# Decoder layer on one core: the last expert layer's down projection as three fp32r products of split operands, one stage later in the order

## What was changed

Only the layer of 8 experts is touched. The down weights and the hidden values `hh` are split too: ScalarE casts them to fp32r (`dh`, `hH`), GpSimd subtracts (`dl`, `hL`). The y step becomes hH*dh + hH*dl + hL*dh, 24 fp32r matmuls of 256 columns where 8 fp32 matmuls were. The weights of the next expert are split at k = 1. The order becomes g1, g2, g3, y0, g0 of the next expert, y1 (`apart_steps`), and the load of the down weights waits for their split instead of for the products that read them.

```diff
+    dh, dl = ([sb(f"{n}{q}", [P, KT, F], f32r) for q in range(2)] for n in ("dh", "dl"))
+    hH, hL = ([sb(f"{n}{r}", [P, KT, HALF], f32r) for r in range(2)] for n in ("hH", "hL"))
...
+    def apart_steps(e, q, run, last=False, between=None):
+        for kind, k in (("g", 1), ("g", 2), ("g", 3), ("y", 0)):
+            run(kind, k, e, q)
+        if between:
+            between()
+        if not last:
+            run("g", 0, e + 1, 1 - q)
+        run("y", 1, e, q)
...
-                steps(j * 2 + q, q, run, end, between)
+                apart_steps(j * 2 + q, q, run, end, between)
...
-                    sp.wait_ge(y2m[1], j * 4 + (q + 1) * 2)
+                    sp.wait_ge(d_low[q], j + 1)
                     apart(sp)
                     load(down, wd_in, j * 2 + (2 + q), q)
...
                         nc.scalar.activation(sg[k % 2][:, :], PG[k % 2][:, :], ACT.Silu).then_inc(sgd[k % 2], 1)
+                        if sems is X2:
+                            act.wait_ge(hd[k % 2], e * 2 + k // 2 + 1)
+                            nc.scalar.copy(hH[k // 2][:, k % 2, :], hh[k // 2][:, k % 2, :]).then_inc(hh_high[k % 2], 1)
+                            if k == 1 and not (isinstance(e, int) and e == E2 - 1):
+                                act.wait_ge(wd_in[1 - q], (e + q) * 8 + 16)
+                                nc.scalar.copy(dh[1 - q][:, :, :], wd[1 - q][:, :, :]).then_inc(d_high[1 - q], 1)
...
             split(0, 0)
+            act.wait_ge(wd_in[0], 16)
+            nc.scalar.copy(dh[0][:, :, :], wd[0][:, :, :]).then_inc(d_high[0], 1)
...
-            pair = third(lambda *step: None, split=split)
+            def down_low(q, count):
+                pool.wait_ge(d_high[q], count)
+                nc.gpsimd.tensor_tensor(dl[q][:, :, :], wd[q][:, :, :], dh[q][:, :, :], ALU.subtract).then_inc(d_low[q], 1)
+            def half_of(e, q):
+                return (e + q) // 2 + 1
+            def hidden_low(kind, k, e, q):
+                if kind == "g":
+                    pool.wait_ge(hh_high[k % 2], e * 2 + k // 2 + 1)
+                    nc.gpsimd.tensor_tensor(hL[k // 2][:, k % 2, :], hh[k // 2][:, k % 2, :], hH[k // 2][:, k % 2, :],
+                                            ALU.subtract).then_inc(hh_low[k % 2], 1)
+                    if k == 1 and not (isinstance(e, int) and e == E2 - 1):
+                        down_low(1 - q, half_of(e, q))
+            down_low(0, 1)
+            pair = third(hidden_low, split=split)
...
-                            pe.wait_ge(wd_in[q], (e - q) * 8 + 16)
+                            pe.wait_ge(d_low[q], (e - q) // 2 + 1)
                         for r in range(2):
-                            pe.wait_ge(hd[r], e * 2 + k + 1)
+                            pe.wait_ge(hh_low[r] if sems is X2 else hd[r], e * 2 + k + 1)
                         for r in range(2):
                             pe.wait_ge(ya[r], e * 2 + k + 1)
                             for n_ in range(2):
+                                if sems is X2:
+                                    t = r * 2 + n_
+                                    terms = [(x_, w, ft) for x_, w in ((hH, dh), (hH, dl), (hL, dh)) for ft in range(KT)]
+                                    for m, (x_, w, ft) in enumerate(terms):
+                                        last = nc.tensor.matmul(PY[r][:, n_ * D:(n_ + 1) * D],
+                                                                x_[k][:, ft, t * P:(t + 1) * P], w[q][:, ft, :],
+                                                                start=(m == 0), stop=(m == len(terms) - 1))
+                                    continue
```

More of the change, by code:

```diff
@@ L1112, in experts @@
     gu2, sg2, h2, y2m, ya2 = two("gu2_mm"), two("sg2_done"), two("h2_done"), two("y2_mm"), two("y2_acc")
+    hh_high, hh_low = two("hh_high"), two("hh_low")
+    d_high, d_low = two("d_high"), two("d_low")
     r_mm, re_done, rt_chain = sem("r_mm"), sem("re_done"), sem("rt_chain")
```

## The program it belongs to

```python
def _L0_ffn_ref(x, Wr, Wg, Wu, Wd):        # x (4,256,256), Wg/Wu (8,256,256), Wd (8,256,256)
    probs = jax.nn.softmax(x @ Wr, axis=-1)
    topk_w, topk_idx = jax.lax.top_k(probs, K)          # K = 2
    topk_w = topk_w / jnp.sum(topk_w, axis=-1, keepdims=True)
    output = jnp.zeros_like(x)
    for i in range(E):                                   # E = 8
        sel = topk_idx == i
        w_i = jnp.sum(topk_w * sel.astype(x.dtype), axis=-1, keepdims=True)
        h = jax.nn.silu(x @ Wg[i]) * (x @ Wu[i])
        e_out = h @ Wd[i]
        output = output + w_i * e_out
    return output
...
x = _layernorm(x + _L0_attn_ref(...), axis=-1)
x = _layernorm(x + _L0_xattn_ref(x, itok, ctx, ctx, ctx), axis=-1)
x = _layernorm(x + _L0_ffn_ref(x, Wr, Wg, Wu, Wd), axis=-1)
```

## The kernel as it stood

| | |
|---|---|
| time, median of 3 runs | 1337.94 us (1336.92 to 1338.77) |
| profiled execution: its time, span | 1337.08 us, 1335.1 us |
| TensorE busy, whole span | 1253.4 us (94%), granted clock 0.978 of 2.4 GHz |
| layer of 8 experts, its products | about 1180 to 1321 us |
| 1190 to 1250 us: TensorE / VectorE / ScalarE / GpSimd busy | 60.0 / 21.2 / 10.8 / 7.5 us, clock 1.00 |
| 1250 to 1318 us: the same | 68.0 / 24.2 / 12.6 / 7.6 us, clock 1.00 |
| 1318 to 1335 us: the same | 7.0 / 9.7 / 2.5 / 0 us, clock 0.87 |
| 1190 to 1318 us: SiLU `sg` (128x512), mean | 597 ns |
| 1190 to 1318 us: product `hh` (128x512), mean | 688 ns |
| 1190 to 1318 us: accumulation `acc` (128x256), mean | 480 ns |
| 1190 to 1318 us: casts `gh`, `uh` (128x512), mean | 610, 620 ns |

### One profiled run, no edit

The page is one execution under the profiler, slowest core; times in us unless marked ns, Lnnn a source line. Parts: engine busy times, 40 slices in busy tenths (PEclk is TensorE's granted clock), DMA queues, the critical chain, the costliest instruction groups (busy, mean ns, idle before and its releaser), DMA issues. The chain is left out here.

```text
span 1335.1 us, 30075 instructions
## 1 busy us (share of the span) xinstructions
PE 1253.4 (94%) x10092; PEld 956.5 (72%) x10092; DVE 1019.5 (76%) x2157; ACT 951.5 (71%) x1759; POOL 576.6 (43%) x686
## 2 busy tenths in 40 slices
PE   3679999999999999999999999999999878989996
PEld 2246777777777777777777777777777767778885
DVE  6657888888888888888888888888888755553334
ACT  1479898888898888888888989888888623231211
POOL 3254555554555545564546555555455321011110
PEclk8789999999999999999999999999999998979999
DMA  3110101010101011020101010101010002001100
GB/s 94 48 37 13 45 22 44 21 43 20 43 20 43 21 42 49 14 63 15 49 16 47 20 43 20 43 20 43 20 43 11 13 4 80 0 16 48 47 31 32
DMA packets 52474, 44.84 MB, mean 34 GB/s; under 512 B 14256, under 2 KB 48048, under 8 KB 52432
## 3 DMA queue, kind: packets, MB, share of 16 engines
q1 hardware_dynamic: 51456, 44.20, 10.9%
q10 hardware_dynamic: 976, 0.10, 0.1%
HBM read 43.11 MB, written 1.18 MB: 33 GB/s over the span
## 5 line engine op out<-in xcount | busy, mean ns | idle before, releaser
L850 DVE SCALAR_TENSOR_TENSOR cv<-PJ,cw,cv 128x510 f32<-128x510 f32 (+2 forms) x384 | 284.9, 743 | 26.1 <-ACT cv L600 18.0
L930 PE MATMUL PJ<-xT,wA 128*128 128x512 f32 x512 | 248.7, 609 | 1.3 <-issue 0.8
L685 ACT CAST both<-PS 128x512 f16<-128x512 f32 x320 | 183.9, 586 | 57.6 <-PE PS L1016 55.2
L867 DVE TENSOR_TENSOR Zn<-PS,lev 128x256 f16<-128x256 f32 x384 | 157.7, 418 | 54.7 <-PE PS L1005 51.6
L930 PEld LDWEIGHTS PJ<-xT,wA 128*128 128x128 f32 x512 | 93.6, 193 | 83.0 <-issue 79.1
L517 POOL TENSOR_TENSOR KQ<-KQ,ln 128x512 f32<-128x512 f32 x64 | 81.5, 1273 | 155.1 <-ACT ln L630 155.1
L830 DVE TENSOR_TENSOR AP<-PJ,Ex 128x512 f32<-128x512 f32 (+1 forms) x256 | 129.5, 548 | 23.6 <-PE PJ L967 19.6
L562 POOL TENSOR_TENSOR W<-y 128x512 f32<-128x512 f32 x64 | 66.7, 1042 | 183.6 <-DVE y L889 183.6
L981 PE MATMUL PJ<-wO,yT 128*128 128x256 f32 x512 | 138.0, 393 | 0.0
L1205 ACT ACTIVATE sg<-PJ 128x512 f32<-128x512 f32 x48 | 28.7, 598 | 142.6 <-PE PS L1415 112.8
L1016 PE MATMUL PS<-both,Zn 128*128 128x64 f16 x1536 | 127.2, 193 | 0.8 <-DVE Zn L867 0.8
(11 more groups left out here) (173 smaller groups left out, 3012.7 us busy)
## 6 DMA issues: line engine op xcount, KB each, us to landing
Gb<-g_rows SPq DMA_DIRECT2D x32, 512.0 KB, 4.6
wA<-in_L_attn_Wqkv SPq DMA_DIRECT2D x64, 128.0 KB, 2.2
wZ<-in_L_attn_Wz SPq DMA_DIRECT2D x16, 256.0 KB, 4.2
wO<-in_L_attn_Wout SPq DMA_DIRECT2D x16, 256.0 KB, 2.7
wg<-in_L_ffn_Wg SPq DMA_DIRECT2D x8, 256.0 KB, 3.0
wu<-in_L_ffn_Wu SPq DMA_DIRECT2D x8, 256.0 KB, 3.4
wd<-in_L_ffn_Wd SPq DMA_DIRECT2D x8, 256.0 KB, 2.7
acc<-in_x SPq DMA_DIRECT2D x2, 512.0 KB, 4.7
```

The costliest lines, as they stand in the source:

```text
L685: nc.scalar.copy(new_columns(both[b], st[1]), PS[b][:, :].rearrange("p (x b w) -> p x b w", x=2, w=1 << st[1])).then_inc(act_step[b], 1)
L850: nc.vector.scalar_tensor_tensor(cv[hf][:, :, s:S], src, cw[:, t, TAPS - 1 - s:TAPS - s], cv[hf][:, :, s:S], ALU.mult, ALU.add).then_inc(p ...
L867: nc.vector.tensor_tensor(parted(Zn[:, b, n - 1, :, :], n, 0), packed(PS[b][:, 0:4 * H], n), mask.to_broadcast((P, 4, H >> n, 1 << n)), AL ...
L930: last = nc.tensor.matmul(PJ[r][:, :], wA[:, k, t, :], xT[:, k, hf * HALF:(hf + 1) * HALF], start=(k == 0), stop=(k == KT - 1))
```

## A guess before measuring

The prediction took TensorE's instruction stream to bound the eight-expert layer; 10.4 us from the projections plus 0.8 us at the end, about 11 us, gave 1338 to 1327 us, with a range of 1322.5 to 1333.

## Measured

The edit saved 0.64% of the run time.

| | before | after |
|---|---|---|
| time, median | 1338.36 us (1336.92 to 1341.29, 4 runs) | 1329.97 us (1329.09 to 1331.5, 4 runs) |
| ratio to before, 95% interval | | 0.9936 (0.9916 to 0.9955) |
| span of the profiled execution | 1335.1 us | 1328.3 us |
| end of the router products to the first final statistics | 141.95 us | 133.25 us |

The change makes the kernel 0.64% faster, about 8.4 us. The last row is worked out from the chains of waits of the two traces: 1322.53 - 1180.58 us before, 1315.73 - 1182.48 us after. This stage holds the changed products, casts and order, and it is 8.7 us shorter; only the split of the first expert's down weights lies in front of it. The spans differ by only 6.8 us because in this execution after, the router products end 1.9 us later.

The account below looks back on a forecast made before the run.

Parts of the forecast that it names:

- TensorE sets the pace of the stage: Eight-expert layer: TensorE is never idle between 1190 and 1318 us at granted clock 1.00, so its own instruction stream bounds it.
- Cost of a product: Down projection: each 256-column product takes 114 to 121 ns, so 24 take 2.8 us instead of 3.45 us.
- The weight load stays hidden: Down projection: a 128x128 weight load needs no more than 110 ns and fits beside each 256-column product.
- The rival of the prediction: Down projection: 188 ns loads that nothing overlaps make it 4.5 us, the kernel 1355 us; chance of slower 0.09.
- Sixteen projections: Eight-expert layer: sixteen down projections on the path each save 0.65 us, 10.4 us in all.
- The end: End of the layer: projection 0 and its accumulation now follow the last gate product, yet about 0.8 us is saved.
- The later place of the projection: New order: 5.5 us of gate and up products before the projection cover the 3.6 us SiLU, product, cast and subtraction chain.

## Looking back

### Why the prediction was right, and which terms were off

The main cause of the measured gain of 8.4 us (1338.36 to 1329.97 us, ratio 0.9936, interval 0.9916 to 0.9955) is the cheaper down projection on TensorE, which is busy without gaps: 24 fp32r products take 2.87 us where 8 fp32 products took 3.45 us. Fifteen projections lie on the path. They took 15 x 3.45 us before and take 14 x 2.87 + 3.11 us after, 8.5 us less. The changed stage, from the end of the router products to the first statistics of the final norm, is 8.7 us shorter in the traces. The order alone, with fp32 products, gave a ratio to the kernel before of 1.0002 (0.9991 to 1.0014); the splitting work and the order together, still with fp32 products, gave 0.9997 (0.9983 to 1.001). Only with the products replaced does the gain appear.

**TensorE sets the pace of the stage: right.** The prediction took this from 60.0 us busy in 60 us at full clock. After the change it is 59.97 of 60, and the 8.5 us saved in the projections came through to the end of the stage.

**Cost of a product: right in kind, a little low.** The prediction gave two ways to carry the 228 ns of a 512-column product to 256 columns: 114 ns if all scales, 121 ns if the 14 ns above the column stream stay. It took 2.8 us for a projection of 24, a value between them; the trace shows 120 ns, 2.87 us for a projection. The second way was right, and the 0.07 us cost 15 x 0.07 = 1.05 us of the forecast.

**The weight load stays hidden: right, and nearly at its limit.** The prediction read from back-to-back fp32 records of 128 columns, 110 ns apart, that a load needs no more than that. These rows bound the load from above only: such a record streams for about 108 ns itself, half of the 216 ns of one of 256 columns. With only 128 of 256 columns computed in the changed kernel and all loads kept, a product still took 110 ns (a projection 2.63 us, where the columns alone would allow about 1.6). So half as many columns buy only 10 ns, and what holds the product at 110 ns, most likely the load, just hides beneath 256 columns. The rival of the prediction, loads of 188 ns that nothing overlaps, would have given projections of 4.5 us; those 188 ns are the recorded length of a load, not the distance between two. The Trainium skill (TensorE: Matmul & The Clock Gate, section LDWEIGHTS) states a load time of columns divided by 1.2, in ns, which is 107 ns for 128 columns; the 110 ns of the run with half the columns, at full clock, agree. On the overlap the Trainium skill (the same page, section The mechanism) has two rules: a load overlaps products in flight only where the row group differs, and a load into the background weight buffer is pulled ahead of products in flight as well. Here all products use all 128 rows, and a 107 ns column stream with a load of about as much recurs every 120 ns and not every 214 ns: the load did overlap, which agrees with the second rule and not with the first, and the measurement decides.

**Sixteen projections: wrong, it is fifteen.** The prediction counted 16 x 0.65 = 10.4 us. The last projection (1322.7 to 1326.2 us before; the table of the kernel before, which ends the layer's products at about 1321 us, leaves it out) runs while VectorE normalises the other half of the tokens and is not on the path, neither before nor after. With 15 the term would have been 9.75 us, and with the measured 2.87 us it is 15 x 0.58 = 8.7.

**The end: wrong in size.** The prediction expected 0.8 us there (its own figures, 1.3 + 3.45 - 2.8 - 1.0, give 0.95), counting the saving on one projection, 0.65 us, a second time. Before, the statistics started 1.26 us after the last gate and up products; now they start 1.0 us after projection 0. That is 0.25 us, and with the new order alone the stage shortened by just 0.27 us.

**Small things left out.** The first projection takes 3.11 us (0.24 us more): its low part leaves GpSimd only at 1194.60 us, behind two subtractions of gate and up weights, and the projection starts 0.25 us after that, so that TensorE, done with its other products at 1194.82, stops for 0.03 us. The first product group behind each projection takes 1.39 instead of 1.37 us (0.3 us in all); 0.2 to 0.3 us came from a slightly earlier full clock at the start of the layer, which is a matter of the single execution. So 8.7 + 0.25 - 0.24 - 0.3 + 0.25 = 8.7 us, the measured difference of the stage, against a forecast of 11.

**The later place of the projection is what lets the gain through: right.** The prediction had the low part of the hidden values ready 3.6 us after its gate and up products, with 5.5 us of other products before its use, and GpSimd busy for 9 us of about 16 per expert. In the trace it took 3.4 us, with 1.9 us to spare (but almost none before the first projection), and GpSimd does 7 subtractions of 1.28 us per expert, 9.0 us of 16.7. With the split products in the old order, where only 2.73 us of products lie between, TensorE stood 13.6 us in all before its projections and the kernel took 1350.65 us, 0.82% more than before. The new order saves nothing measurable by itself; it keeps the chain of SiLU, product, cast and subtraction off the path.

### What to carry to other kernels

Replacing one fp32 product by three fp32r products of split operands pays where TensorE is the bound and the two splitting engines have room: here 3.45 us became 2.87 us for a projection of 512 tokens from 256 to 256 features, a sixth and not the quarter that counting columns alone (24 x 107 ns = 2.57 us) would give. Check the distance from producer to consumer first: the added cast and subtraction lengthened that chain from about 1.3 to 3.4 us, and one more step of other work in between decided between 0.6% faster and 0.8% slower. When a saving is multiplied by a count, take the count from the chain of waits, since the last copy of a step often runs in another engine's shadow.

### What the runs showed of the hardware beyond what was expected

- A projection that starts after TensorE stood idle for 0.7 to 0.9 us takes 3.11 us, the same 24 products back to back behind other products 2.87 us. These added 0.24 us do not depend on the length of the stop: after the 0.03 us in front of the changed kernel's first projection it was 3.11 us too, and with half the columns the first projection took 2.87 us after 0.01 us, the others 2.63. So even a wait of 0.01 to 0.03 us costs about 0.24 us more than its own length. In the stream the first product starts 0.16 us before the last one ahead of it ends (1244.96 against 1245.12 us), which a stop takes away.
- fp32r products of 512 and 256 columns take 227 and 120 ns, so about 13 ns above one column per cycle at 2.4 GHz, where each of the two records of an fp32 product of 256 columns takes 216 ns, 2 ns above two cycles per column. The cause of this difference was not tested.
- With 128 columns an fp32r product takes 110 ns, most likely set by its weight load, while f16 products of 64 columns with 128x128 loads of their own start 30 ns apart; the gate and up products behind such a projection then took 2.83 us instead of 2.75, so 0.08 of the 0.24 us that a projection of short products saves is given back by the next ones.
